# Attention and linear attention on eight cores: fillers ahead of TensorE's work, biases on two queues, a third set of probabilities

## The diff under test

Eight steps `warm` (bf16 matmuls on the identity matrix, their results used by nobody) stand at the head of the plan; they wait only for the identity matrix, and the wait for the weights moves to TensorE's first product. The q biases and the v bias are issued by SyncE's queue behind the first image, the k biases stay with ScalarE, and each kind has its own semaphore. A third set of probabilities lies in `l_raw` and `q_act[1]`, which are free until the attention ends; the exponential of slot s waits for the weighing of slot s-3. The whole plan has a new order. In the front, `mx` steps come in runs of at most five.

```diff
 SCHEDULE = """
 # Front.
-k.0.0 kf.0.0 load_x.0 load_x.1 fills.0 qf.0.0 v.0.1 mx*5 q.0.0 mx*3 load_rest mx k.0.1 mx*2 kf.0.1 v.0.0 mx*4 v.1.1
-mx*2 load_stack.0.1.0 mx*5 load_stack.0.1.k w_qkv.0.0 q.0.1 mx*4 k.1.0 load_stack.0.0.0 mx*3 w_proj.0.0 mx*4 v.1.0 mx
-mxT.0.0 load_stack.0.0.k mx k.1.1 mx_rows.0 mx*2 load_stack.1.1.k beff.0.0 mx*3 fills.1 mx q.1.0
+warm*8 qf.0.0 fills.0 load_x.0 kf.0.0 k.0.0 mx*2 load_bias load_x.1 mx load_rest mx q.0.0 mx*2 load_stack.0.1.0 mx*2
+k.0.1 mx*4 kf.0.1 load_stack.0.1.k v.0.0 load_stack.0.0.k mx*5 v.0.1 mx*4 q.0.1 load_stack.0.0.0 mx*3 w_qkv.0.0
+w_proj.0.0 mx*2 v.1.1 mx*2 k.1.0 mx*2 mx_rows.0 mx*5 mxT.0.0 mx*2 k.1.1 beff.0.0 mx*2 v.1.0 fills.1 q.1.0 mx*3
 # Slot 0.
-scores mx q.1.1 mx scores
+scores q.1.1 scores mx*2 load_stack.1.0.k
 # Slot 1.
-scores load_stack.1.0.k mx*3 scores mx weigh pw_full mx
+scores mx*3 pw_full scores weigh padding load_stack.1.1.k mx
...
 # Slot 15.
-scores mx*2 weigh scores mx*2 padding weigh mx*2
+scores mx*3 scores mx weigh mx*3
...
 # Behind all attention.
...
-BIAS_DMAS = 2 * QUADS + 1
+BIAS_DMAS = {"k": QUADS, "q": QUADS, "v": 1}
+IDENT_STEPS = 2
...
+        def probs_of(s, i):
+
+            if s % 3 < 2:
+                return probs[:, s % 3, SETS[i][0]:SETS[i][-1] + 1, :]
+            return (l_raw[:, 1, :] if i == 0 else q_act[1][:, :]).rearrange("p (h n) -> p h n", n=HALF)
...
+                elif kind == "load_bias":
+                    for u in range(QUADS):
+                        sp.dma_start(bq[64 * u:64 * u + 64, 0:1], b_parts[0, u],
+                                     allow_slow_non_contiguous=True).then_inc(bias_loaded["q"], 16)
+                    sp.dma_start(bq[:, 4:5], b_in.rearrange("(h t d) -> t h d", t=3, d=DH)[2]).then_inc(
+                        bias_loaded["v"], 16)
...
-            pe.wait_ge(front_loaded, 16 * WEIGHT_DMAS["front"])
             for step in PLAN:
                 kind = step[0]
                 if kind == "unit":
                     key = step[1:]
+                    if COUNT.unit[key] == 0:
+                        pe.wait_ge(front_loaded, 16 * WEIGHT_DMAS["front"])
                     wait_bank(key)
                     product(*key, bank(key)).then_inc(unit_full, 1)
                 elif kind == "warm":
 
-                    pe.wait_ge(consts_ready, 1)
+                    pe.wait_ge(const_step, IDENT_STEPS)
                     wait_bank(step)
-                    pe.matmul(misc_bank[:, :], filler[:, 0:128], filler[:, :].unsqueeze(1).broadcast_to((128, 2, 256)),
+                    pe.matmul(bank(step), filler[:, 0:128], filler[:, :].unsqueeze(1).broadcast_to((128, 2, 256)),
                               start=True, stop=True)
...
-                    act.wait_ge(bias_loaded, 16 * BIAS_DMAS)
+                    act.wait_ge(bias_loaded[name], 16 * BIAS_DMAS[name])
...
-            for t in (1, 0):
-                for u in range(QUADS):
-                    act.dma_start(bq[64 * u:64 * u + 64, t:t + 1],
-                                  b_in.rearrange("(u h t d) -> t u d h", u=QUADS, t=3, d=DH)[t, u],
-                                  allow_slow_non_contiguous=True).then_inc(bias_loaded, 16)
-            act.dma_start(bq[:, 4:5], b_in.rearrange("(h t d) -> t h d", t=3, d=DH)[2]).then_inc(bias_loaded, 16)
+            for u in range(QUADS):
+                act.dma_start(bq[64 * u:64 * u + 64, 1:2], b_parts[1, u],
+                              allow_slow_non_contiguous=True).then_inc(bias_loaded["k"], 16)
...
-                    need(act, pv_done, s - 1)
+                    need(act, pv_done, s - 2)
                     act.wait_ge(st_full, len(SETS) * s + i + 1)
-                    act.activation(probs[:, s % 2, heads, :], st[:, heads, :], ACT.Exp, scale=SCALE).then_inc(
+                    act.activation(probs_of(s, i), st[:, heads, :], ACT.Exp, scale=SCALE).then_inc(
                         probs_ready, 1)
```

More of the change, by code:

```diff
@@ L176 @@
+w_proj.0.0 mx*2 v.1.1 mx*2 k.1.0 mx*2 mx_rows.0 mx*5 mxT.0.0 mx*2 k.1.1 beff.0.0 mx*2 v.1.0 fills.1 q.1.0 mx*3
 # Slot 0.
-scores mx q.1.1 mx scores
+scores q.1.1 scores mx*2 load_stack.1.0.k
 # Slot 1.
-scores load_stack.1.0.k mx*3 scores mx weigh pw_full mx
+scores mx*3 pw_full scores weigh padding load_stack.1.1.k mx
 # Slot 2.
-scores load_stack.0.0.1 load_conv_w mx*2 scores weigh mx conv_w
+scores mx load_stack.0.0.1 scores mx*2 weigh mx_rows.1 mx*2 load_conv_w
 # Slot 3.
-scores mx_rows.1 mx w_pw.0.0 scores mx*2 weigh mx
+scores*2 w_pw.0.0 mx weigh mx
@@ L184 @@
 # Slot 4.
-scores mx scores mx*3
+scores mx*2 scores mx*2
 # Slot 5.
-scores mx weigh mx scores mx*3 weigh load_stack.0.1.1
+scores mx weigh mx*3 scores mx
 # Slot 6.
-scores mx mxT.0.1 weigh mx scores load_stack.1.0.0 mx
+scores conv_w mx weigh mxT.0.1 weigh scores mx*2
 # Slot 7.
-scores mx*2 scores mx*2 weigh mx*2
+scores mx*2 scores mx weigh mx*3
 # Slot 8.
-scores mx scores mx o_copy.0 weigh mx
+scores*2 mx o_copy.0 weigh load_stack.0.1.1 mx
 # Slot 9.
-scores*2 osum.0.0 mx*2 weigh mx*2 den.0.0 weigh o_wide.0 mx
+scores mx*2 o_wide.0 scores load_stack.1.0.0 mx*2
@@ L196 @@
 # Slot 10.
+scores osum.0.0 mx weigh mx*2 den.0.0 weigh mx*2 scores mx
+# Slot 11.
 scores mx*2 scores mx*2
-# Slot 11.
-scores mx scores mx*2 weigh mx*2
 # Slot 12.
-scores*2 mx*3 weigh
+scores weigh mx*2 scores mx*2
 # Slot 13.
-scores mx*2 scores mx*2 weigh mx mxT.0.2
+scores mx mx_rows.2 weigh mx scores mx*2 weigh mx
 # Slot 14.
-scores mx scores mx
+scores mxT.0.2 scores mx
 # Slot 15.
-scores mx*2 weigh scores mx*2 padding weigh mx*2
+scores mx*3 scores mx weigh mx*3
 # Slot 16.
-scores mx scores mx o_copy.1 mx weigh mx
+scores*2 mx weigh mx*3 weigh mx o_copy.1
@@ L210 @@
 # Slot 17.
-scores mx mx_rows.2 scores mx osum.0.1 o_wide.1 mx
+scores o_wide.1 mx osum.0.1 scores mx*2 weigh den.0.1 mx
 # Slot 18.
-scores mx weigh*2 mx den.0.1 scores mx*2 wout.0.0 mx*2
+scores mx weigh mx*2 wout.0.0 scores mx*2
 # Slot 19.
-scores qkv.0.0 pool.0.0.0 mx weigh scores mx pool.0.0.0 qkv.0.2 mx
+scores qkv.0.0 mx*2 pool.0.0.0 scores weigh mx qkv.0.2 dve.0.0.0
 # Slot 20.
-scores mx scores mx pool.0.0.0 rnm.0.0 mx*2 weigh mx*2 dve.0.0.0
+scores mx*2 pool.0.0.0 rnm.0.0 scores mx*2
@@ L218 @@
 # Slot 21.
-scores qkv.0.4 pool.0.0.0 scores mx pool.0.0.0*2 mx weigh mxT.0.3 mx*2 mx_rows.3 weigh
+scores weigh mx*2 pool.0.0.0 qkv.0.4 scores mx
 # Slot 22.
-scores mx scores mx dve.0.0.0 mx
+scores mxT.0.3 weigh mx*2 weigh mx_rows.3 dve.0.0.0 mx pool.0.0.0 scores mx rnm.0.1 mx
 # Slot 23.
-scores rnm.0.1 scores mx*2 pool.0.0.0 weigh mx*3
+scores*2 mx*3 weigh pool.0.0.0
 # Slot 24.
-scores*2 weigh mx pool.0.0.0 o_copy.2 mx
+scores mx*3 scores dve.0.0.0 weigh mx o_copy.2 mx*2
 # Slot 25.
-scores*2 mx load_stack.1.0.1 mx*2 weigh mx
+scores weigh scores mx*2
@@ L228 @@
 # Slot 26.
-scores o_wide.2 mx scores osum.0.2 mx*2 weigh mx
+scores osum.0.2 mx scores o_wide.2 mx pool.0.0.0 mx weigh mx
 # Slot 27.
-scores mx pool.0.0.0 den.0.2 mx scores load_stack.1.1.0 mx pool.0.0.1 mx
+scores mx load_stack.1.0.1 load_stack.1.1.0 pool.0.0.0 den.0.2 mx scores
 # Slot 28.
-scores dve.0.0.0 mx weigh mx*2 scores dve.0.0.0 pool.0.0.0 mx weigh
+scores mx pool.0.0.1 mx dve.0.0.0 weigh mx scores mx*2 weigh mx pool.0.0.0 mx_rows.4
 # Slot 29.
-scores mx*2 pool.0.0.0 scores mx weigh mx
+scores pool.0.0.0 mx scores mx weigh mx*2
@@ L236 @@
 # Slot 30.
-scores mx scores mxT.1.0 weigh mx_rows.4 mx
+scores mxT.1.0 scores mx*2 weigh pool.0.0.0*2
 # Slot 31.
-scores mx*3 weigh mx pool.0.0.0*2 scores mx*3
+scores mx*2 pool.0.0.1 pool.0.0.0 mx weigh mx scores mx
 # Slot 32.
-scores mx o_copy.3 weigh mx*2 pool.0.0.1 scores osum.0.3 mx*2 pool.0.0.1 o_wide.3
+scores mx*2 o_copy.3 mx weigh pool.0.0.0 mx*2 scores mx*2 dve.0.0.1
 # Slot 33.
-scores mx pool.0.0.1 mx dve.0.0.0 weigh scores mx pool.0.0.1 mx den.0.3
+scores osum.0.3 o_wide.3 scores pool.0.0.1 mx*2 weigh mx den.0.3 mx dve.0.0.0 dve.0.0.1 weigh pool.0.0.1
@@ L244 @@
 # Slot 34.
-scores mx scores pool.0.0.1 mx weigh dve.0.0.0 mx wout.0.1
+scores pool.0.0.1 pool.0.0.0 mx*2 wout.0.1 scores mx*2
 # Slot 35.
-scores mx*2 scores dve.0.0.1 qkv.0.1 pool.0.0.0 mx*2 weigh mx qkv.0.3 mx pool.0.1.0
+scores qkv.0.1 mx pool.0.0.1 load_stack.1.1.1 mx weigh mx*2 pool.0.1.0 dve.0.0.0 qkv.0.3 mx dve.0.0.0 scores mx
+qkv.0.5
 # Slot 36.
-scores mx*2 scores dve.0.1.0 load_stack.1.1.1 mx dve.0.0.0 qkv.0.5 pool.0.0.0 weigh rnm.0.2 pool.0.1.0 mx
+scores mx dve.0.1.0 weigh scores mx rnm.0.2 mx dve.0.0.0
@@ L250 @@
 # Slot 37.
-scores mx scores pool.0.0.0 mx*2 weigh
+scores mx scores mx dve.0.0.0 pool.0.0.0 mx pool.0.1.0 weigh mx
 # Slot 38.
-scores mx*2 rnm.0.3 load_conv.0 mx scores mx pool.0.1.0 dve.0.0.0
+scores rnm.0.3 mx load_conv.0 scores mx
 # Slot 39.
-scores pool.0.1.0 mx mxT.1.1 pool.0.0.1 mx weigh mx scores rvk.0.0 mx_rows.5 mx weigh pool.0.1.0 mx dve.0.1.0 rden.0.0
+scores mxT.1.1 pool.0.1.0 mx weigh dve.0.0.1 weigh mx*2 rvk.0.0 dve.0.1.0 pool.0.1.0 mx scores mx
 # Slot 40.
```

(98 more changed lines are left out.)

## What the kernel has to compute

```python
def attention(x, W_proj, b_proj, W_out, b_out):      # x: 16 x 128 x 32 x 32
    xs = x.reshape(b, c, s).transpose(0, 2, 1)
    q, k, v = split((xs @ W_proj + b_proj).reshape(b, s, 8, 48), 3)
    w = softmax(einsum('bshd,bthd->bsth', q, k) * SCALE, axis=2)
    res = einsum('bsth,bthd->bshd', w, v).reshape(b, s, 128)
    return (res @ W_out + b_out + xs).transpose(0, 2, 1).reshape(b, c, hh, ww)

def linear_attention(x, w_qkv, w_dw, w_pw, w_proj):
    qkv = conv(x, w_qkv)
    agg = conv(conv(qkv, w_dw, groups=384, pad=2), w_pw, groups=48)
    q, k, v = relu(...), relu(...), ...              # of qkv and agg, 32 groups of 8 channels
    vk = einsum('bhdn,bhen->bhde', pad(v, 1.0), k)
    out = einsum('bhde,bhen->bhdn', vk, q)
    return x + conv(out[:, :, :-1] / (out[:, :, -1:] + EPS), w_proj)
```

## The kernel as it stood

| what | value |
|---|---|
| time, median of two runs | 383.76 us |
| the profiled execution: time / span of its slowest core (5) | 382.42 / 380.7 us |
| span and mean granted TensorE clock, core 5 | 380.7 us, 0.919 |
| the same, core 4 (the shortest) | 369.7 us, 0.954 |
| TensorE busy, core 5 | 350.7 us (92%) |
| VectorE / ScalarE / GpSimd busy, core 5 | 296.2 / 234.3 / 145.1 us |
| TensorE busy, core 5, 0 to 10 / 10 to 20 / 20 to 56 us | 4.87 / 6.70 / 36.0 us |
| granted clock, core 5, 12 to 56 us | 0.50 |
| granted clock, core 5, 60 to 290 / 290 to 320 / 350 to 381 us | 1.00 / 0.83 / 0.88 |
| TensorE's waits for the exponentials (scores on probs), core 5 | 1.8 us in 4 waits |

### One profiled run, no edit

One profiled execution on the slowest core, in us unless ns is written; L12 is line 12 of the kernel. 1 busy time (PEld: TensorE's weight loads), 2 busy tenths in 40 slices (PEclk: granted clock), 3 DMA queues, 4 the chain that ended last, 5 costly groups with the idle time before them and its releaser, 6 DMA issues.

```text
span 380.7 us, 6437 instructions; the slowest of 8 cores (369.7 to 380.7 us)
## 1 busy us (share of the span) xinstructions
PE 350.7 (92%) x2280; PEld 158.0 (41%) x2280; DVE 296.2 (78%) x513; ACT 234.3 (62%) x358; POOL 145.1 (38%) x137
## 2 busy tenths in 40 slices
PE   5699996999999999999999999898899689988986
PEld 1325342323323333333345434354455335675753
DVE  7153679998997798999898789878966657899932
ACT  1322116566766888888895977579986515674620
POOL 3351338109000232235254561556254324764610
PEclk9655559999999999999999999999999859999978
DMA  5208804923000003000230050003500310000001
GB/s 139 46 21 127 102 1 70 130 16 85 0 1 2 0 4 84 0 21 23 61 81 3 2 124 18 2 1 90 132 3 3 77 48 3 0 2 2 28 28 56
DMA packets 16320, 15.55 MB, mean 41 GB/s; under 512 B 6640, under 2 KB 12704, under 8 KB 16288
## 3 DMA queue, kind: packets, MB, share of 16 engines
q1 hardware_dynamic: 15568, 15.14, 19.9%
q10 hardware_dynamic: 720, 0.00, 0.1%
HBM read 1.76 MB, written 1.05 MB: 7 GB/s over the span
## 4 chain that ended last, share of the span: by engine, by line
PE 75%; DVE 14%; ACT 3%; issue 3%; ACTq 2%; DMA 1%; POOL 1%; POOLq 0%; DVEq 0%
PE o_ps L1111 16%; PE st L1095 12%; PE mxs L1072 9%; DVE mx_half L1371 7%; PE misc L975 5%; DVE dw L1400 3%; PE mxs L1064 3%; PE st L975 2%; PE misc L943 2%; PE st L882 2%; PE st L1064 2%; ACT probs L1196 2%; PE misc L937 2%; PE misc L1072 2%; PE st L887 1%
## 5 line engine op out<-in xcount | busy, mean ns | idle before, releaser
L866 POOL TENSOR_TENSOR dw<-dw,dw_product 128x448 f32<-128x448 f32 (+3 forms) x93 | 106.0, 1150 | 160.1 <-ACT dw_product L1243 124.5
L1196 ACT ACTIVATE probs<-st 128x1024 f32<-128x1024 f32 x128 | 127.1, 1023 | 49.5 <-PE st L1095 39.0
L1371 DVE TENSOR_REDUCE mx_half<-mxs 128x1 f32<-128x512 f32 x200 | 131.1, 683 | 31.1 <-PE st L1064 18.6
L1400 DVE SCALAR_TENSOR_TENSOR dw<-padded,w_dw_sb,dw 128x448 f32<-128x448 f32 (+3 forms) x107 | 79.4, 778 | 6.5 <-POOL dw L866 6.0
L1095 PE MATMUL st<-q_stack,k_stack 99*128 99x512 bf16 (+1 forms) x320 | 74.9, 337 | 3.4 <-ACT probs L1196 1.8
L1111 PE MATMUL o_ps<-probs,v_sb 128*32 128x512 f32 (+1 forms) x640 | 69.6, 529 | 0.2 <-DVE mx_half L1371 0.2
L1072 PE MATMUL mxs<-k_stack,q_stack 96*128 96x512 bf16 x186 | 66.3, 385 | 2.8 <-DVE mx_half L1371 2.3
L1243 ACT ACTIVATE dw_product<-padded,w_dw_sb 128x448 f32<-128x448 f32 (+3 forms) x93 | 58.7, 656 | 5.6 <-POOL dw L866 5.6
L1095 PEld LDWEIGHTS st<-q_stack,k_stack 99*128 99x128 bf16 x320 | 28.8, 98 | 38.0 <-issue 11.8
L1072 PEld LDWEIGHTS mxs<-k_stack,q_stack 96*128 96x128 bf16 x186 | 17.6, 97 | 55.1 <-DVE mx_half L1371 39.6
L1111 PEld LDWEIGHTS o_ps<-probs,v_sb 128*32 128x32 f32 x640 | 15.2, 111 | 23.4 <-issue 15.2
(11 more groups left out here) (223 smaller groups left out, 401.5 us busy)
## 6 DMA issues: line engine op xcount, KB each, us to landing
q_stack<-dw SPq DMA_DIRECT2D x48, 64.0 KB, 2.6
k_stack<-dw SPq DMA_DIRECT2D x24, 128.0 KB, 5.5
k_stack<-padded SPq DMA_DIRECT2D x32, 81.0 KB, 2.1
k_stack<-padded SPq DMA_DIRECT2D x16, 126.0 KB, 2.4
k_stack<-padded SPq DMA_DIRECT2D x16, 72.0 KB, 2.1
x_all<-in_x SPq DMA_DIRECT2D x4, 256.0 KB, 6.8
out<-x_all SPq DMA_DIRECT2D x4, 256.0 KB, 2.0
q_stack<-mx_part SPq DMA_DIRECT2D x18, 4.0 KB
```

What stands on the lines that cost most here:

```text
L866: pool.tensor_tensor(acc, acc, dw_product[:, adds % PRODUCTS, 0:n], ALU.add).then_inc(pool_adds, 1)
L1196: act.activation(probs[:, s % 2, heads, :], st[:, heads, :], ACT.Exp, scale=SCALE).then_inc(probs_ready, 1)
L1371: dve.tensor_reduce(mx_half[:, g % 2, at, kh:kh + 1], banks[COUNT.bank[step]], AX.X, ALU.max).then_inc(mx_taken, 1)
L1400: ins = dve.scalar_tensor_tensor(out=acc, in0=taps_of(b, c, t, tap), scalar=w, in1=acc, op0=ALU.mult, op1=ALU.add)
```

## Forecast, written ahead of the run

The prediction took TensorE as the bound nearly everywhere, busy for 350.7 of the slowest core's 380.7 us. It summed 383.8 - 11 (full clock) - 3 (earlier maxima) = 369.8 us and predicted 370 us, range 362 to 379.

## Measured

Change in run time: -7.2%.

The changed kernel took 354.4 us (354.15, 354.46 and 354.49), against 382.85 us for the kernel before in the same comparison: a ratio of 0.928, with a 95% interval of 0.921 to 0.935, so 7.2% less time. In the profiled execution the eight cores span 350.0 to 352.5 us, where they spanned 369.7 to 380.7 us before.

The account below looks back on a forecast made before the run.

Parts of the forecast that it names:

- the front, put at 14 us: Start of the kernel up to the maxima: full clock worth about 11 us on slow cores, earlier maxima another 3 us.
- new order and third set, put at nothing: Probabilities and tail: third set removes TensorE waits of 1.8 us in all; reordered tail neutral, plus or minus 3 us.
- The idle stretch before the maxima costs the clock, and the split of the biases takes it away.: Front: key biases alone stay ahead of ScalarE's work, two transfers instead of five, helping leave no 4 us idle stretch.
- The fillers together with it hold the clock.: Front, 1.5 to 5 us: filler matmuls plus split bias wait let all cores begin the maxima at full clock.
- The maxima of sixteen rows let the clock fall at once: Rival, front: fillers don't hold the clock, only the 5 us earlier start counts, about 378.5 us; within 2% had chance 0.22.
- Maxima from 9.5 us at full clock as on the best core, worth 11 + 3 us.: Front: full clock as on core 4 saves about 11 us; maxima at about 9.5 instead of 12.47 us, another 3.
- The third set takes away waits of 1.8 us in all, the tail is neutral.: Third set of probabilities removes TensorE's 1.8 us of waits for exponentials; reordered tail neutral, plus or minus 3 us.
- the 0.6 us for the fillers: Front: the filler matmuls may delay TensorE's first product by 0.6 us.
- 383.8 less 5 us: Rival's sum: only the earlier start of the maxima counts, 5 us of 15.30, giving about 378.5 us.

## Review

### Why the prediction was right in its direction and short in its size

The kernel before took 382.85 us and the changed one 354.4 us (ratio 0.928, 0.921 to 0.935). The prediction was 370 us with a range of 362 to 379 us: faster, as forecast, but twice as much, and outside the range. The main cause of the outcome is that TensorE no longer stands idle just before the first maxima (for 4.05 us on the slowest core, for 1.8 us or more on seven of eight) and so does not do the work of the front at half clock: the front of the slowest core went from 61.7 to 41.3 us and the mean granted clock in it from 0.64 to 0.92. That is 20.4 of the 28.2 us of its span; the other 7.8 us come from the new order of the plan together with the third set of probabilities. Two terms of the prediction's sum failed: the front, put at 14 us, gave 20.4 us, and new order and third set, put at nothing, gave 7.8 us.

- "The idle stretch before the maxima costs the clock, and the split of the biases takes it away." Right, and shown. With the biases by kind alone the old kernel took 368.7 us instead of 381.8 us (ratio 0.967, 0.964 to 0.970): TensorE waited 0.81 instead of 4.05 us before its fourth product, and the front shrank by 13.8 us to 47.9 us, close to the 14 us that the prediction gave the whole front. The prediction named only the wait for the transfer, but on the slowest core most of the delay was issuing: ScalarE came to its table load at 8.52 us before and at 3.71 us after the change, and waited for the transfer for 1.96 and 1.82 us. The Trainium skill's page "TensorE: Matmul & The Clock Gate", in its section "What's actually happening", says that throttled is the default state and activity releases it. The traces agree: without fillers the first pair of product passes takes 2.04 or 2.05 us on every core, and 1.02 us once the clock is up.
- "The fillers together with it hold the clock." Wrong as to the fillers. They raise the clock before the first product on some cores (in the changed kernel the first pair takes 1.10 us on two cores and 1.22 to 1.91 us on six). Alone in the kernel before they gave 377.5 us in a single run, beside 377.4 to 383.1 us without them, as the idle stretch behind them, 2.9 to 5.0 us, took the clock away again. The changed kernel without them took 354.9 us, the same time. With them the eight cores have their first scores within 2.5 us of each other, without them one core is at 47.2 us. That core made up for it in the tail, 73.3 us against 77.9 us, where the granted clock stayed near 1.00 instead of falling to 0.74 to 0.76. The fillers themselves don't cause this fall: with the fillers in and all biases back on one queue, all eight cores kept 0.89 or more there, and their last scores lay 7.9 us apart instead of 1.3. That eight cores in step are the reason is argued from these three traces, not shown by a run of its own. The Trainium skill's page "TensorE: Matmul & The Clock Gate", section "Seeing it yourself", tells of a peak-current limit at 13/16 of the clock once three cores of a die run dense matmuls. The 0.81 recorded here from 324 to 340 us is that figure; but from 60 to 290 us all eight cores had TensorE busy for 97% of the time at 0.99 or 1.00, so the traces don't bear out the condition as it stands.
- "The maxima of sixteen rows let the clock fall at once", the prediction's rival. Not so: in the changed kernel all of them ran at full clock, from 8.44 to 30 us.
- "Maxima from 9.5 us at full clock as on the best core, worth 11 + 3 us." The mechanism was right, the term too small: 20.4 us. The prediction took core 4 of before as the best that could be had, but that core lost its clock at about 27 us in the midst of busy work and had its first scores at 49.2 us; the changed kernel has them at 41.3 us. With the biases alone the slowest core still needed 47.9 us. What brings it to 41.3 us is the new order, in which at most five sixteen-row maxima stand in a row instead of seven (with the bf16 maxima behind them the last row is seven long too); the fillers added nothing. What the order gave is again clock. In the old order the clock fell within the run of seven, on four of eight cores to 0.50 from 30 to 40 us, while cores that kept it had their first scores at 43.4 us with the biases alone and at 40.9 us with the fillers too, as early as in the new order (40.5 to 43.0 us). That the length of this run is the reason wasn't tried by itself, and two of the eight cores went through it at 1.00.
- What the prediction did not see at all: the new order shortens the idle stretch even without the split of the biases, since `qf` and `kf`, which the maxima need, no longer stand behind a key tile that waits for them. With all biases put back on one queue and one semaphore the stretch was at most 0.73 us on four cores and 2.1 to 2.8 us on the others, two of which lost the clock, and the kernel took 356.4 to 359.9 us (ratio 0.939, 0.933 to 0.944). Either part alone keeps most of the clock; their gains do not add.
- "The third set takes away waits of 1.8 us in all, the tail is neutral." This step failed, by 7.8 us: neither was given anything in the sum, which names the 1.8 us and does not subtract them. The third set was priced by the waits of the old order, but it lets an order be used that had waits of its own without it. With two sets in the new order the kernel took 357.7 and 360.0 us, and the attention 240.7 instead of 233.3 us; the old order with two sets took 238.5 us. So the order alone would have lost 2 us there, and the pair of them gained 4.3 us. The tail went from 81.4 to 77.9 us, and has 76.9 us with two sets as well: that part is the order's, in spite of a lower clock. On a core that kept 1.00 (without the fillers) the new tail took 70.6 us.

The sums have two more slips, neither of which decides anything: the 0.6 us for the fillers are named and not added, and 383.8 less 5 us is 378.8, not 378.5.

What stays open: which of the moved steps shortened the attention and the tail, and how long an idle stretch costs the clock. Its length alone doesn't tell: stretches of 2.41 and 2.84 us lost it and one of 2.76 us kept it in the same execution, and in the kernel without fillers one core of eight lost it at 13 us after only 1.06 us.

### What to carry to other kernels

Look at what TensorE does just before it loses its clock, not at whether it has been warmed: an idle stretch of 4 us on small transfers (here biases, 64 at a time) cost 14 us behind it, as the work ran at half speed, and eight warm-up matmuls ahead of it gave no gain that could be measured. Take out of the first wait whatever the first work does not need: a semaphore that counts all kinds of a transfer makes the first user wait for the last kind, and each issue on an engine's own queue delays that engine. And price a further buffer by the order that it allows, not by the waits of the order at hand; when cores differ in a profile, ask what the best of them still lost.

### What the runs showed of the hardware that was not expected

- The granted clock fell from 1.00 to 0.50 with TensorE 100% busy, in a run of fp32 matmuls over 16 rows (24 to 28 us with the biases alone), and stayed at 0.50 for about 15 us of busy work that mixed such matmuls with full ones. Two of the eight cores went through the same run at 1.00. Before the change the clock of the slowest core stayed at 0.50 from 12 to 56 us, with TensorE busy from 15 us on.
- At the start of a program the granted clock is recorded as 1.00, while the first fp32 passes of 512 columns ran at half rate (2.05 us a pair, 1.02 to 1.10 us when warm). Only durations show it.
- In the tail of the changed kernel the granted clock was 0.81, a third value beside 0.50 and 1.00, on all eight cores, and the tail took 77.9 us there, against 70.6 us on a core that kept 1.00 without the fillers.
- Issuing a small transfer of biases with a strided pattern took ScalarE 0.6 us as a rule, but one such issue in the kernel before took 3.5 us on core 5 (four took 5.36 us) and one in the changed kernel with the old biases 3.2 us on core 1 (four took 5.09 us). The transfers landed 4.4 us after their issue in the changed kernel.
